# Weighted row sums split between VectorE and TensorE, one-hot comparisons split two and two, node numbers by one broadcast load

## The edit

In the loop, VectorE compares slots 0 and 1 and ScalarE slots 2 and 3, so ScalarE makes two comparisons in place of three. VectorE adds the weighted rows of slots 0 and 1 only. For slots 2 and 3 ScalarE writes two diagonal blocks of weights, TensorE multiplies them with the gathered rows into one PSUM buffer pR (four f32 matmuls of 128x384), and VectorE adds pR to acc in the next group. VectorE's comparisons move from behind source to behind the weights. weight has two buffers. The row of node numbers is float16 (it was f32).

Before the loop, the ten matmuls and copies fall away. The stage before stores the node numbers to HBM, one broadcast load brings them to all partitions, and VectorE converts them. VectorE clears half of counts, and ScalarE copies zeros over the other half.

```diff
+        perm_d = dram("perm_d", (NP,), I32)
...
-        def gather_rows(pool, b, table, field, used, words=F32):
+        def gather_rows(pool, b, table, field, readers, words=F32):
...
-                    used.wait(pool, i, w - U)
+                    for used in readers:
+                        used.wait(pool, i, w - U)
                     pool.sem_inc(b["posted"], 1)
                     rows_of(pool, b, w % U, table, field, words)
...
+                    sp.dma_start(perm_d.rearrange("(t p) -> p t", p=P), perm[:, 0:NT], allow_slow_non_contiguous=True)\
+                      .then_inc(perm_out, 16)
...
+            BY_DVE = 2
...
-            weight = sb("weight", [P, S], F32, st)
+            weight = [sb(f"weight{k}", [P, S], F32, st) for k in range(2)]
+            share = [sb(f"share{k}", [P, S - BY_DVE, P], F32, st) for k in range(2)]
             source = [sb(f"source{k}", [P, S], F32, st) for k in range(2)]
-            permf = sb("permf", [P, NT], F32, st)
-            diag = sb("diag", [P, NT, P], F32, st)
+            node_i = nrow[:].bitcast(I32)
+            of_node = sb("of_node", [P, NP], F16, st)
+            zero = sb("zero", [P, P], F32, st)
...
-            pN = pb("pN", [P, 512], F32, st)
-            dve_step, node_ok, diag_ok, evac_ok = sems(st, "dve_step", "node_ok", "diag_ok", "evac_ok")
-            used = Signal(st, "used", S, U, U)
+            pR = pb("pR", [P, 2, 512], F32, st)
...
+                    sp.dma_start(node_i, perm_d.partition_broadcast(P)).then_inc(nodes_in, 16)
                     load_records(sp, b)
...
-                    gather_rows(pool, b, y_d, 1, used, words=I32)
+                    pool.memset(zero[:], 0.0).then_inc(zero_ok, 1)
+                    gather_rows(pool, b, y_d, 1, (used, summed), words=I32)
...
-                    act.wait_ge(node_ok, NT)
-                    turns = act.value_load(ctl[0:1, C_TURNS:C_TURNS + 1], min_val=1, max_val=MAX_TURNS)
+                    shared.open(act)
+                    act.wait_ge(zero_ok, 1)
+                    rest = counts[:, LATER:NT].rearrange("p c t d -> p (c t) d")
+                    act.activation(rest, over(zero[:], 1, [P, (NT - LATER) * (NT + 1), P]), ACT.Copy).then_inc(cleared, 1)
+                    act.wait_ge(node_ok, 1)
+
+                    def compare(i, u, k):
+                        j = BY_DVE + k
+                        last = S - BY_DVE
+                        equal_act.wait(act, i, u - 1 if k == 0 else u, last if k == 0 else k)
+                        act.activation(far[:], of_node[:], ACT.Square, bias=source[u % 2][:, j:j + 1], scale=-1.0)\
+                           .then_inc(far_ok.sem, 1)
+                        far_ok.wait(act, i, u, k + 1)
+                        act.activation(equal[u % 2][j], far[:], ACT.Relu, bias=1.0, scale=-1.0).then_inc(equal_act.sem, 1)
+
+                    turns = turns_of(act)
                     with act.Fori(0, turns) as i:
                         for u in range(U):
                             source_ok.wait(act, i, u)
                             turned.wait(act, i, u - 2)
-                            for k, j in enumerate(ACT_SLOTS):
-                                equal_act.wait(act, i, u - 1 if k == 0 else u, len(ACT_SLOTS) if k == 0 else k)
-                                act.activation(far[:], of_node[:], ACT.Square, bias=source[u % 2][:, j:j + 1], scale=-1.0)\
-                                   .then_inc(far_ok.sem, 1)
-                                far_ok.wait(act, i, u, k + 1)
-                                act.activation(equal[u % 2][j], far[:], ACT.Relu, bias=1.0, scale=-1.0)\
-                                   .then_inc(equal_act.sem, 1)
+                            compare(i, u, 0)
+                            weight_ok.wait(act, i, u)
+                            summed.wait(act, i, u - 2)
+                            for k in range(S - BY_DVE):
+                                last = act.activation(share[u % 2][:, k, :], ident[:], ACT.Copy,
+                                                      scale=weight[u % 2][:, BY_DVE + k:BY_DVE + k + 1])
+                            last.then_inc(shared.sem, 1)
+                            compare(i, u, 1)
...
-                    for t in range(NT):
-                        pe.wait_ge(diag_ok, t + 1)
-                        if t > 0:
-                            pe.wait_ge(node_ok, t)
-                        pe.matmul(pN[:, 0:P], ones[:], diag[:, t, :], start=True, stop=True).then_inc(evac_ok, 1)
...
+                            shared.wait(pe, i, u)
+                            rows_wait(pe, b, i, u)
+                            added.wait(pe, i, u - 1)
+                            for k in range(S - BY_DVE):
+                                for q, lo, up in HB:
+                                    last = pe.matmul(pR[:, q, 0:HALF], share[u % 2][:, k, :], b["row"][u][:, BY_DVE + k, lo:up],
+                                                     start=k == 0, stop=k == S - BY_DVE - 1)
+                            last.then_inc(summed.sem, 1)
                             equal_dve.wait(pe, i, u)
                             equal_act.wait(pe, i, u)
                             counted.wait(pe, i, u - 2)
...
-                    pre.mark(dve.memset(counts[:], 0.0))
-                    pre.mark(dve.memset(pC[1][:], 0.0))
                     pre.mark(dve.tensor_copy(identb[:], ident[:]))
                     pre.mark(dve.tensor_copy(b["left"][:], degr[:]))
-                    pre.link(dve.tensor_copy(permf[:], perm[:, 0:NT]))
-                    for t in range(NT):
-                        dve.tensor_scalar(diag[:, t, :], ident[:], permf[:, t:t + 1], None, ALU.mult).then_inc(diag_ok, 1)
-                    for t in range(NT):
-                        dve.wait_ge(evac_ok, t + 1)
-                        dve.tensor_copy(of_node[:, t * P:(t + 1) * P], pN[:, 0:P]).then_inc(node_ok, 1)
-                    dve.wait_ge(node_ok, NT)
+                    dve.wait_ge(nodes_in, 16)
+                    dve.tensor_copy(of_node[:], node_i).then_inc(node_ok, 1)
+                    pre.mark(dve.memset(counts[:, 0:LATER], 0.0))
+                    pre.mark(dve.memset(pC[1][:], 0.0))
+                    pre.mark(dve.memset(pR[:], 0.0))
+                    pre.wait()
+                    dve.wait_ge(cleared, 1)
+                    dve.wait_ge(node_ok, 1)
                     dve.wait_ge(b["slot_ok"], 1)
...
+                    def add(i, off, tile):
+
+                        summed.wait(dve, i, off)
+                        used.wait(dve, i, off)
+                        into = split(of_acc(tile))
+                        dve.tensor_tensor(into, into, halves(pR), ALU.add).then_inc(added.sem, 1)
...
-                            used.wait(dve, i, u - 1)
...
-                            dve.tensor_scalar(equal[u % 2][0], of_node[:], source[u % 2][:, 0:1], None, ALU.is_equal)\
-                               .then_inc(equal_dve.sem, 1)
...
-                            v.mark(dve.tensor_reduce(weight[:], of_rel[:], X, ALU.add))
+                            shared.wait(dve, i, u - 2)
+                            used.wait(dve, i, u - 2)
+                            v.mark(dve.tensor_reduce(weight[u % 2][:], of_rel[:], X, ALU.add))
                             v.wait()
-                            dve.tensor_tensor(weight[:], weight[:], w[:], ALU.mult).then_inc(weight_ok.sem, 1)
+                            dve.tensor_tensor(weight[u % 2][:], weight[u % 2][:], w[:], ALU.mult).then_inc(weight_ok.sem, 1)
+                            for j in range(BY_DVE):
+                                dve.tensor_scalar(equal[u % 2][j], of_node[:], source[u % 2][:, j:j + 1], None, ALU.is_equal)\
+                                   .then_inc(equal_dve.sem, 1)
+                            add(i, u - 1, t[u])
                             weight_ok.wait(dve, i, u)
                             rows_wait(dve, b, i, u)
-                            into = acc[:, ds(tile, 1), 0:D].rearrange("p o f -> p (o f)")
-                            for j in range(S):
-                                used.wait(dve, i, u, j)
-                                dve.scalar_tensor_tensor(out=into, in0=b["row"][u][:, j, :], scalar=weight[:, j:j + 1], in1=into,
-                                                         op0=ALU.mult, op1=ALU.add).then_inc(used.sem, 1)
+                            into = of_acc(tile)
+                            for j in range(BY_DVE):
+                                if j == 0:
+                                    added.wait(dve, i, u - 1)
+                                else:
+                                    used.wait(dve, i, u, j)
+                                dve.scalar_tensor_tensor(out=into, in0=b["row"][u][:, j, :], scalar=weight[u % 2][:, j:j + 1],
+                                                         in1=into, op0=ALU.mult, op1=ALU.add).then_inc(used.sem, 1)
```

(82 more changed lines are left out.)

## The computation

```python
# x: nodes x 768; src, dst: 20000 edges, sorted by dst; edge_type: 0..33
seg = edge_type * n + dst
agg = segment_sum(x[src], seg, num_segments=N_REL * n)
cnt = segment_sum(ones, seg, num_segments=N_REL * n)
mean = agg.reshape(N_REL, n, -1) / maximum(cnt, 1.0).reshape(N_REL, n, 1)
h1 = einsum('rni,rio->no', mean, W_rel) + x @ W_root + b_rgcn
xw = h1 @ W_gcn
deg = segment_sum(ones, dst, num_segments=n) + 1.0
dinv = rsqrt(deg)
norm = dinv[src] * dinv[dst]
out = segment_sum(xw[src] * norm[:, None], dst, num_segments=n)
out = out + xw * (dinv * dinv)[:, None] + b_gcn
```

## The kernel as it stood

| | |
|---|---|
| median of 3 executions | 3604.05 us (3603.04 to 3604.49) |
| profiled execution | 3608.54 us, span 3606.6 us |
| busy share of the span | TensorE 80%, VectorE 66%, ScalarE 50%, GpSimd 43% |
| 3000 to 3100 us, inside the changed loop: busy us of 100 | TensorE 46.11, VectorE 90.32, ScalarE 87.76, GpSimd 44.49 |
| the same stretch: granted TensorE clock, DMA share | 0.66, 0.56 |
| ScalarE, one comparison | 1362 ns (square) and 1270 ns (relu) |
| ScalarE, one diagonal of weights, 128x128 f32, in the attention stage | 386 ns |
| TensorE, f32 matmuls 128x384 in the attention stage at clock 0.98 | 16 in 5.32 us |
| TensorE, 40 matmuls of the counts, at the low clock | two in 0.21 us, 4.3 us in all |

### Profiler output for the unedited kernel

The page is one execution under the profiler, slowest core; times in us unless marked ns, Lnnn a source line. Parts: engine busy times, 40 slices in busy tenths (PEclk is TensorE's granted clock), DMA queues, the critical chain, the costliest instruction groups (busy, mean ns, idle before and its releaser), DMA issues. The chain is left out here.

```text
span 3606.6 us, 59098 instructions
## 1 busy us (share of the span) xinstructions
PE 2867.7 (80%) x12870; PEld 2109.7 (58%) x12871; DVE 2393.1 (66%) x4961; ACT 1802.2 (50%) x5371; POOL 1545.8 (43%) x1910
## 2 busy tenths in 40 slices
PE   0495888888879789999678999999999934444799
PEld 0253444444445455555347999999999924444455
DVE  5233888988857688888575565555555479999212
ACT  0011788888822122222335665566665658888300
POOL 1574455555446444443114555444445444444000
PEclk6698999999989899999788999999999956666899
DMA  1334344444421455555228777777777545555200
GB/s 35 107 96 132 120 123 124 124 124 124 141 75 45 146 155 150 160 156 171 74 76 264 239 241 246 239 238 238 237 242 237 171 158 175 168 182 172 95 14 30
DMA packets 172177, 544.79 MB, mean 151 GB/s; under 512 B 53843, under 2 KB 54855, under 8 KB 171826
## 3 DMA queue, kind: packets, MB, share of 16 engines
q0 software_dynamic: 82000, 370.33, 32.7%
q1 hardware_dynamic: 69826, 127.73, 11.2%
q10 hardware_dynamic: 20304, 46.21, 4.2%
HBM read 460.66 MB, written 83.80 MB: 151 GB/s over the span
## 5 line engine op out<-in xcount | busy, mean ns | idle before, releaser
L2144 PE MATMUL pO<-wh,gT 128*128 128x384 f32 x3264 | 865.2, 339 | 16.4 <-ACT gT L2095 14.1
L759 POOL DMA_INDIRECT row<-fs_d,rec x400 | 437.8, 1095 | 551.7 <-PE pA L1279 212.5
L2144 PEld LDWEIGHTS pO<-wh,gT 128*128 128x128 f32 x3264 | 593.0, 188 | 25.3 <-ACT gT L2095 20.9
L2144 PE MATMUL pO<-wl,gT 128*128 128x384 f32 x1632 | 546.4, 335 | 0.0
L2158 DVE TENSOR_SCALAR cntge<-pT 128x768 int32<-128x768 int32 x137 | 131.2, 958 | 420.4 <-PE pT L482 215.2
L2270 PE MATMUL pC<-identb,own 128*128 128x128 bf16 x960 | 193.2, 305 | 235.8 <-ACT cntge L2251 120.9
L979 ACT ACTIVATE sj<-sj 128x96 f32<-128x96 f32 x1176 | 313.1, 268 | 90.9 <-DVE sj L1098 83.9
L759 POOL DMA_INDIRECT row<-y_d,rec x200 | 202.9, 1014 | 248.9 <-DVE acc L2343 198.9
L2095 ACT ACTIVATE gT<-cntge 128x256 fp32r<-128x256 f32 x822 | 294.7, 411 | 29.4 <-DVE cntge L2161 3.9
L2144 PEld LDWEIGHTS pO<-wl,gT 128*128 128x128 f32 x1632 | 307.5, 188 | 0.0
L1279 PE MATMUL pA<-row,share 128*128 128x384 f32 x768 | 265.6, 500 | 30.7 <-ACT share L1245 30.7
(11 more groups left out here) (367 smaller groups left out, 5948.7 us busy)
## 6 DMA issues: line engine op xcount, KB each, us to landing
fdt<-in_L_gnn_W_rel_dram SPq DMA_DIRECT2D x170, 384.0 KB
startrow<-seen_d ACTq DMA_DIRECT2D x141, 320.0 KB
raw<-in_L_gnn_W_rel_dram SPq DMA_DIRECT2D x34, 384.0 KB
row<-fs_d,rec POOLq DMA_INDIRECT x400
kept_d<-fdt SPq DMA_DIRECT2D x10, 384.0 KB
kept<-kept_d SPq DMA_DIRECT2D x1, 3840.0 KB
fs_d<-of SPq DMA_DIRECT2D x9, 388.0 KB
fd_d<-of SPq DMA_DIRECT2D x9, 388.0 KB, 2.5
```

Of the source, the lines that this page charges most:

```text
L759: pool.indirect_dma_start(b["row"][u][:, j, :].bitcast(words), None, table, bass.IndirectOffsetOnAxis(ap=b["rec"][u][:, 2 * j + field:2 * ...
L2144: last = pe.matmul(pO[:, q, 0:HALF], gT[:, c, half, :].bitcast(F32R), w[:, c, lo:up].bitcast(F32R), start=c == 0 and k == 0, stop=c == KC ...
```

## Expected

The prediction took VectorE to bound the loop, with ScalarE close behind. From 3604 us it took 41 for the loop and 15 for the start, added 1 for the last addition and 3 for waits: 3552 us, range 3538 to 3580.

## On the chip

New time over old: 0.9841, so faster.

| | before | after |
|---|---|---|
| median | 3604.27 us (3603.04 to 3606.59, 4 executions) | 3550.23 us (3536.97 to 3551.26, 4 executions) |
| span of the profiled execution | 3606.6 us | 3548.4 us |
| ratio to before | | 0.9841, 95% interval 0.9817 to 0.9865 |

The account below looks back on a forecast made before the run.

Parts of the forecast that it names:

- two weighted additions off VectorE, one from PSUM on it: In a loop group: two additions at 1.04 us leave VectorE, one of some 1.0 us with wait comes; 1.1 us gained.
- two comparisons for one: In a loop group on VectorE: two float16 comparisons replace one float32, about 0.2 us more.
- the last addition: After the loop: the final addition of the row sums from PSUM gives back 1 us.
- VectorE bounds the loop: In the loop: VectorE, busy for 90% of a group's 8.96 us, waits only on its own short links.
- Size of the loop's gain: In the loop: VectorE then needs near 8.1 us a group, so 48 groups gain 41 us.
- Float16 makes the comparison faster: VectorE's comparison in the loop: with float16 in, 0.5 to 0.55 us each instead of 0.89.
- the rival: In the loop: mixed 16-bit kinds slow comparisons to 1.48 us; group 9.9 us, kernel 3633 us; slower by over 0.2%: 0.03.
- The other rival: In the loop: float16 comparison no faster than float32; a group gains only 0.3 us, 3575 us; no chance of its own.
- ScalarE fits beside it: In a loop group: ScalarE's two comparisons and two diagonals take about 6.1 us and fit, with no new wait.
- TensorE fits beside it: In a loop group: 4.3 us plus four f32 matmuls, 1.3 us at full clock or 2.7 at half, fit.
- The start: Ahead of the loop: clearing of counts to first group falls from 29.2 to about 14 us, 15 us gained.
- 3 us for new waits between engines: An allowance of 3 us added to the summed time of 3549 us for waits between engines.

## Looking back

### Why the prediction was nearly right in its sum, and where its terms missed

The forecast was 3552 us in a range of 3538 to 3580; 3550.23 was measured. The main cause of the gain is the split of the weighted row sums, which took two of four additions of 768 off VectorE, the engine that set the time of each group, and gave it one addition from PSUM in return: a group fell from 8.95 to 8.03 us, 44 us over 48 groups. With all four rows put back on VectorE and the rest of the change kept, a group took 9.06 us and the kernel 3600.44 us. A cheaper start of the stage gave another 16 us, and a store that it needs cost about 8.

The terms of the forecast beside what the two traces have, in us (gained is positive):

| term | forecast | traces |
|---|---|---|
| in a group: two weighted additions off VectorE, one from PSUM on it | 1.1 | 0.93 |
| in a group: two comparisons for one | -0.2 | -0.13 |
| in a group: the gap between weights and first weighted addition | nothing | 0.22 |
| in a group: the short instructions ahead of the weights | nothing | -0.06 |
| the loop, with the last addition | 41 - 1 = 40 | 45.0 |
| start of the stage | 15 | 13.1, and 2.8 ahead of VectorE's first instruction |
| waits between engines | -3 | none seen in the loop |
| the store in the stage ahead | nothing | -7.7 |
| sum | 52 | 53.2 |

The lines for a group are of one group; the medians over all 48 lie within 0.02 us of them. The medians of the times differ by 54.0 us. The spans of the two traces differ by 58.2; the 5 us more come from work ahead that the change does not touch and that ended 4.9 us earlier; over the eight traces its end scatters by 8 us.

- **VectorE bounds the loop (right).** The forecast took a group of 8.96 us to be VectorE's own work. With all four rows put back on VectorE, and only the comparisons split two and two, the kernel gained next to nothing though ScalarE's work had fallen by a third (88 to 58 us of 100). With the node numbers in float32 the 0.65 us more of comparison lengthened each group by 0.64 us (3579.20 us). With TensorE's row sum done twice nothing moved (3549.39 us).
- **Size of the loop's gain (right mechanism, its terms off both ways).** The rows gained less than forecast: the addition from PSUM with its wait takes 1.18 us, not 1.0. The comparisons cost less: two in float16 hold VectorE for 0.93 us where one in float32 held it for 0.80. And one gain was not in the sum: before, the first weighted addition started 0.30 us behind the last instruction on the weights it needs; now the comparisons stand there and start after 0.08 us. Over 48 groups this term makes some 11 us; without it the loop would have gained about 34 us in place of the 40 forecast, and not 45.
- **Float16 makes the comparison faster (right).** 886 ns became 564 ns, a little above the estimate of 500 to 550. The Trainium skill, VectorE: DVE Perf Modes, section The perf-mode tier table, has tensor_scalar in SBUF at twice the base rate for float32 and at four times for bfloat16. At the 0.96 GHz that the Trainium skill states in VectorE: DVE Perf Modes, section Specifications, 1280/4 cycles in place of 1280/2 are an estimate of 333 ns less. The trace agrees with 322 ns less. In the other kernels with float16 numbers the comparison took 549 to 618 ns; what moves it was not tried. That the input is float16 and the output bfloat16 did no harm, so the rival fell by which mixed kinds would drop the comparison to the 1.48 us of a two-operand addition. The other rival, a float16 comparison no faster than the float32 one, was priced at 0.3 us gained a group and 3575 us; with float32 numbers 0.28 us were gained and the kernel took 3579.20 us.
- **ScalarE fits beside it (right, but only with the move of the comparison).** ScalarE needs 5.8 us a group (3081.54 to 3087.34 in the trace after), forecast 6.1. With its third comparison given back it is busy for 97 us of 100, and the kernel takes 3577.81 us, 8.56 us a group. So of 0.92 us a group 0.53 would be lost without that move. The two parts of the change need each other: the split of the comparisons alone gains nothing in the loop, the split of the rows alone less than half of it.
- **TensorE fits beside it (right, at half the true price).** The forecast had 1.3 us for the four f32 matmuls at the full clock and 2.7 at half, from 16 records in 5.32 us of an earlier stage. Those 16 records are eight matmuls: each f32 matmul of 128x384 leaves two. The four took 2.82 us at a granted clock of 1.00, and at 0.50 a pitch of 0.64 us makes 5.1 us of their eight records. With the 4.3 us of the 40 other matmuls at the low level that is an estimate of 9.4 us a group, more than VectorE's 8.03. By that estimate TensorE fitted only because its granted clock rose, to 0.93 in the loop; the forecast had it fit at either level. A kernel held at the low level was not tried.
- **The start (right in its total, by two errors).** The forecast had 14 us from VectorE's first instruction to the first group, so 15 gained; the trace has 16.1 us and 13.1 gained. The load of the node numbers landed 3.9 us after its issue, not 3, and the clearing of counts began only 1.4 us after the conversion. But that first instruction also came 2.8 us sooner behind the last store of the stage ahead (9.7 us in place of 12.5), which was not forecast. All five traces with the new start have 9.5 to 9.7 us there, the three with the old one 12.5 or 12.6; what makes it shorter was not tried.
- **The price of the store ahead of the stage (the step that was left out).** Node numbers go to HBM as 1280 pieces of 4 bytes. The sum had nothing for it. While it ran, for about 9 us, the transfers of a stage that needs a gather for every tile fell from 321 to 17 GB/s. TensorE stood still for 5.4 us, and the next tile, at a granted clock of 0.50 in its first 5 us, took 9.85 us in place of 6.90. The store alone, added to the kernel before, cost 7.2 us (3610.32 against 3603.14 us). With the old start and no store, behind the new loop, the kernel took 3557.35 us: the new start with its store is worth about 7 us by the medians, not 16.
- **3 us for new waits between engines (missed).** None showed in the loop: VectorE's waits there are for its own results, 0.15 to 0.24 us each.

That the sum came within 2 us of the measured time is partly luck. The loop gained 5 us more than forecast, the 3 us of waits did not come and the start gained 1 us more; the store took back 7.7 us that were not foreseen.

### What to carry to other kernels

Find the engine whose own work fills the loop, and ask of each instruction on it whether an engine with room can do it; then check the engine next to it, since here ScalarE, left with its three comparisons, would have taken over as the limit at 8.56 us a group where 8.03 were reached. When an engine's price is read off a trace, count first how many records one instruction of the program leaves: here an f32 matmul leaves two, and TensorE's share was forecast at half of what it took. A small store is not free because it is small: cost it by its pieces and by who needs the queues at that moment, also in the stage ahead of the one you change. When a forecast sum fits, compare its terms with the trace one by one before trusting the model behind it.

### What the runs showed of the hardware

- **TensorE's clock rose with its work.** In the loop before it was busy for 46 us of 100 at a granted clock of 0.66, a mixture of 1.2 and 2.4 GHz; with the row sums added, 70 us of 100 at 0.93; with the row sums doubled, 95 us at 1.00. The pitch of two of the counts matmuls went from 0.21 us (at the low level) to 0.11 us, so the old ones became cheaper beside the added ones: 40 took 4.3 us at the low level and about 2.2 us at the full clock. With the doubled row sums the time stayed the same, so TensorE was not the limit at these clocks; at the low level throughout it would have been, by the estimate of 9.4 us a group above.
- **A store of 5 KB slowed all transfers for about 9 us.** The packets under 512 B rose from 53843 to 55154 in the profile, 1311 more, near the 1280 elements. The Trainium skill, DMA: Bandwidth & Descriptors, section Rules for kernel authors, says that a transfer whose last dimension is not contiguous becomes one descriptor per element; the count agrees. The stall was not the same in every execution: TensorE's wait for a gather there was 5.4 us in the kernel after, 5.8 with the store alone and with all rows on VectorE, 3.1 with float32 node numbers and 3.5 with the doubled row sums. With three comparisons on ScalarE no wait carries the gather's name, but one tile took 13.2 us in place of 6.9 there (2801.53 to 2814.71). The stage with the store was 6 to 11 us longer than without it in all six traces.
